# Second layer of a two-layer GNN: own rows turned by VectorE in the first layer and loaded by feature, normalised rows gathered

### Which function is being tuned?

```python
h = jnp.maximum(_layernorm(x, axis=-1), 0.0)
# layer 0, R = 3 relations
out = h @ W_self + b_self
for r in range(3):
    agg = segment_sum(h[src] * (edge_type == r)[:, None], dst)
    out = out + jnp.maximum((h + agg) @ W1[r] + b1[r], 0.0) @ W2[r] + b2[r]
x = x + out
h = jnp.maximum(_layernorm(x, axis=-1), 0.0)
# layer 1: edges and self loops, dinv = 1 / sqrt(degree)
z = h @ W_gcn
agg = segment_sum(z[src] * (dinv[src] * dinv[dst])[:, None], dst) + b_gcn
x = x + agg @ W_dense + b_dense
```

### Which lines change?

`mid` loses its four extra values. In layer 0, one block behind, ScalarE normalises the finished rows (with dinv in the scale) into `hn`; they are stored as rows in `normed`, and VectorE turns them in 32 x 32 squares into `turned`, which goes to DRAM by feature. GpSimd adds the last bias to the residual there (`finish`), before `mid` is stored. In layer 1 the transposes of `aggregate1` and the activations of `own1` are gone. The turned block is loaded, and VectorE adds it to the four banks behind the gathered sums. Gathered rows come from `normed` and need no activation but the split. The SBUF tensors are laid out anew.

```diff
     x_blocks, out_blocks = in_blocks(x), in_blocks(out)
 
-    mid = nc.dram_tensor("mid", [N, XW], F32, kind="Internal").ap()
-    mid_blocks = in_blocks(mid)
...
+
+    turned_dram = nc.dram_tensor("turned", [NB * D, BN], F32, kind="Internal").ap()
+    turned_blocks = turned_dram.rearrange("(b c p) n -> b p c n", c=KC, p=128)
 
     def tail_rows(a, j):
...
@@ -267,11 +271,11 @@
                 act.wait_ge(self.var_ready, b + 1)
                 act.activation(self.root[:, :], self.v[:, :], ACT.Sqrt).then_inc(self.root_ready, 1)
 
-            def relu_on_scalar(self, act, b, rows):
+            def relu_on_scalar(self, act, b, to, rows, nodes_of=range(J)):
                 act.wait_ge(self.norm_ready, b + 1)
-                for j in range(J):
-                    act.activation(rows[:, j, :], rows[:, j, :], ACT.Relu, bias=self.shift[:, j:j + 1],
-                                   scale=self.y[:, j:j + 1]).then_inc(self.ready, 1)
+                for j in nodes_of:
+                    act.activation(to[:, j, :], rows[:, j, :], ACT.Relu, bias=self.shift[:, j:j + 1],
+                                   scale=self.scale[:, j:j + 1]).then_inc(self.ready, 1)
 
         def split_product(pe, bank, stationary, moving, start, stop):
...
-                    def load_tail(to, source, width, signal, n):
+                    def load_tail(to, source, signal, n):
                         for j in range(1, len(TAIL)):
-                            sp.dma_start(to[0:TAIL[j], j, 0:width], tail_rows(source, j)).then_inc(tail_in, 16)
+                            sp.dma_start(to[0:TAIL[j], j, :], tail_rows(source, j)).then_inc(tail_in, 16)
                         sp.wait_ge(tail_in, 16 * (len(TAIL) - 1) * n)
-                        sp.dma_start(to[0:TAIL[0], 0, 0:width], tail_rows(source, 0)).then_inc(signal, 16)
-
-                    def store(b):
-                        sp.wait_ge(outs.norm_ready, b + 1)
+                        sp.dma_start(to[0:TAIL[0], 0, :], tail_rows(source, 0)).then_inc(signal, 16)
+
+                    def keep(b):
+
+                        sp.wait_ge(outs.ready, J * (b + 2))
+                        sp.dma_start(normed_blocks[b], hn[:, :, :]).then_inc(normed_out, 16)
+                        sp.wait_ge(finished, b + 1)
                         sp.dma_start(mid_blocks[b], res[:, :, :]).then_inc(stored, 16)
                         sp.wait_ge(stored, 16 * (b + 1))
 
+                    def store_turned(b, rows):
+
+                        sp.wait_ge(turned_made, J * (b + 2))
+                        block_rows = turned_dram[bass.ds(D * b, D), :]
+                        for q in range(Q):
+                            sp.dma_start(block_rows[:, q * 128:(q + 1) * 128].rearrange("(k i) n -> i k n", i=SQ),
+                                         rows[SQ * q:SQ * (q + 1), :, :, :].rearrange("i k a n -> i k (a n)"))\
+                                .then_inc(turned_out, 16)
+
                     def load1(b, slot):
                         sp.dma_start(res1[slot][:, :, :], mid_blocks[b]).then_inc(res_in1[slot], 16)
+
+                    def load_turned1(b, slot):
+                        sp.dma_start(turned1[slot][:, :, :], turned_blocks[b]).then_inc(turned_in1[slot], 16)
 
                     for i, a in enumerate((dst, edge_type, src)):
...
+                    sp.wait_ge(gt_stored, 16)
                     load(res, 0, res_in)
-                    with sp.Fori(0, NB - 2) as b:
-                        sp.wait_ge(t_done, 2 * (b + 1))
-                        load(h, b + 1, x_in)
-                        store(b)
-                        load(res, b + 1, res_in)
+                    for b in (1, 2):
+                        sp.wait_ge(t_done, 2 * b)
+                        load(h, b, x_in)
+                    with sp.Fori(1, NB - 3) as b:
+                        keep(b - 1)
+                        load(res, b, res_in)
+                        sp.wait_ge(t_done, 2 * (b + 2))
+                        load(h, b + 2, x_in)
+                        store_turned(b - 1, turned)
+                    keep(NB - 4)
+                    load(res, NB - 3, res_in)
                     sp.wait_ge(t_done, 2 * (NB - 1))
-                    load_tail(h, x, D, x_in, 1)
-                    store(NB - 2)
-                    load_tail(res, x, D, res_in, 2)
+                    load_tail(h, x, x_in, 1)
+                    store_turned(NB - 4, turned)
+                    keep(NB - 3)
+                    load(res, NB - 2, res_in)
+                    store_turned(NB - 3, turned)
+                    keep(NB - 2)
+                    load_tail(res, x, res_in, 2)
+                    store_turned(NB - 2, turned)
                     sp.wait_ge(z_done, STEPS * NB - KC)
                     sp.wait_ge(g_ready, KC * R * NB)
                     sp.dma_start(gt_whole[:, :, :].rearrange("p k n -> p (k n)"), gcn_t_dram).then_inc(fuse_in, 16)
+                    sp.wait_ge(normed_out, 16 * NB)
+                    sp.wait_ge(turned_out, 16 * Q * NB)
                     sp.dma_start(dense_whole[:, :, :], w_dense.rearrange("(k p) n -> p k n", p=128)).then_inc(fuse_in, 16)
+                    sp.wait_ge(z_done, STEPS * NB)
+                    load_turned1(0, 0)
                     sp.wait_ge(c_done, J * (STEPS * NB - KC + 2))
                     load1(0, 0)
                     for j, k in enumerate(TAIL):
-                        sp.wait_ge(evacuated, J * NB + j + 1)
-                        sp.dma_start(tail_rows(mid, j)[:, 0:D], res[0:k, j, 0:D]).then_inc(stored_rows, 16)
-                    sp.wait_ge(outs.norm_ready, NB)
-                    sp.wait_ge(stored_rows, 16 * len(TAIL))
-                    with nc.allow_non_contiguous_dma(reason="four values to a row"):
...
+                    load_turned1(1, 1)
                     load1(1, 1)
-                    sp.wait_ge(rows1[R - 1].gathered, 16)
+                    sp.wait_ge(finished, NB)
...
-                                sp.dma_start(tail_rows(out, j), res1[i][0:k, j, 0:D]).then_inc(stored1[i], 16)
+                                sp.dma_start(tail_rows(out, j), res1[i][0:k, j, :]).then_inc(stored1[i], 16)
                             sp.wait_ge(stored1[i], 16 * (turn + len(TAIL)))
                             return
+                        if left > 3:
...
+
+                    def finish(b):
+
+                        pool.wait_ge(outs.ready, J * (b + 2) if b is not NB - 1 else J * NB + len(TAIL))
+                        pool.wait_ge(biases_copied, 2)
+                        pool.tensor_tensor(res[:, :, :], res[:, :, :],
+                                           bias2[:, :].unsqueeze(1).to_broadcast([P, J, D]), ALU.add).then_inc(finished, 1)
 
                     gather(0, True)
                     gather(1)
-                    pool.wait_ge(gt_stored, 16)
-                    pool.memset(res[:, :, D:XW], 0.0).then_inc(cleared, 1)
-                    with pool.Fori(0, NB - 1) as b:
+                    gather(2)
+                    gather(3, residual_of=0)
+                    gather(4)
+                    with pool.Fori(1, NB - 1) as b:
                         gather(R * b + 2)
-                        residual(b)
-                        gather(R * b + 3, degrees_of=b)
+                        finish(b - 1)
+                        gather(R * b + 3, residual_of=b)
                         gather(R * b + 4)
                     gather(R * NB - 1)
+                    finish(NB - 2)
                     residual(NB - 1)
-                    degrees(NB - 1)
 
...
                                 .then_inc(rows1[tile].gathered, 16)
-
-                    def add_bias(b, place, tiles=J):
-                        pool.wait_ge(h_ready1, J * b + tiles)
-                        to = res1[place % RES]
-                        for j in range(tiles):
-                            pool.tensor_tensor(to[:, j, 0:D], to[:, j, 0:D], bias2[:, :], ALU.add).then_inc(biased1, 1)
 
                     def body1(b, turn, i, left):
                         if left > 2:
                             gather1(b + 2, i + 2)
                         if left > 1:
-                            add_bias(b + 1, i + 1, J if left > 2 else len(TAIL))
                             for r in range(R):
                                 more1.on_gpsimd(pool, rounds, R * (b + 1) + r, (u_ready, KC * (b + 2)), last_row)
...
-                    pool.wait_ge(stored, 16 * (NB - 1 + len(TAIL)))
+                    pool.wait_ge(normed_out, 16 * (NB + len(TAIL)))
                     gather1(0, 0)
                     gather1(1, 1)
-                    pool.wait_ge(biases_copied, 2)
-                    pool.wait_ge(u_ready, KC)
-                    add_bias(0, 0)
+                    finish(NB - 1)
                     for r in range(R):
                         more1.on_gpsimd(pool, rounds, r, (u_ready, KC), last_row)
...
@@ -711,10 +750,16 @@
```

(150 more changed lines are left out.)

49 lines of the change are left out of this document (24 added, 25 removed).

### What did one profiled run look like?

How to read it: one execution, slowest core, us unless ns; L and a number is a source line. 1 busy time by engine, 2 the same in 40 slices (tenths; PEclk the granted TensorE clock), 3 DMA queues, 4 the chain that set the end, 5 groups by cost and what they waited for, 6 DMA issues and landing times.

```text
span 1943.2 us, 26704 instructions
## 1 busy us (share of the span) xinstructions
PE 1907.6 (98%) x8592; PEld 1575.5 (81%) x8592; DVE 1411.7 (73%) x2771; ACT 835.0 (43%) x1408; POOL 356.6 (18%) x385
## 2 busy tenths in 40 slices
PE   7899999999999999999999999999999998999999
PEld 5678888888888888888888888888888886888887
DVE  6786677776767767667777676776766766788886
ACT  4434343343443433434334344343343446555553
POOL 1101101011010110110101101011011014755552
PEclk9999999999999999999999999999999999999999
DMA  5302202012021020210201201102011024455453
GB/s 181 117 6 71 73 7 73 31 44 72 7 74 69 12 74 5 70 71 8 73 28 49 74 7 73 68 11 74 7 70 63 5 74 135 150 183 170 165 167 117
DMA packets 67830, 137.36 MB, mean 71 GB/s; under 512 B 7227, under 2 KB 7243, under 8 KB 67424
## 3 DMA queue, kind: packets, MB, share of 16 engines
q1 hardware_dynamic: 58038, 115.34, 16.7%
q0 software_dynamic: 9600, 20.59, 3.8%
q10 hardware_dynamic: 42, 0.02, 0.0%
HBM read 104.76 MB, written 42.17 MB: 76 GB/s over the span
## 4 chain that ended last, share of the span: by engine, by line
PE 93%; DVE 4%; ACT 1%; issue 1%; DMA 1%; SPq 0%; POOL 0%; DVEq 0%; POOLq 0%; ACTq 0%
PE out_bank L279 18%; PE out_bank L280 18%; PE out_bank L281 18%; PE hid_bank L279 11%; PE hid_bank L281 10%; PE hid_bank L280 10%; PE sum_bank L1158 3%; PE sum_bank L1292 1%; PE hid_bank L1292 1%; PE hid_bank L1285 1%; PE sum_bank L1285 1%; DVE w_lo L380 1%; DVE ht L867 1%; PE out_bank L1321 1%; DVE hid_lo L899 0%
## 5 line engine op out<-in xcount | busy, mean ns | idle before, releaser
L279 PE MATMUL hid_bank<-g_hi,w_hi 128*128 128x512 f32 (+1 forms) x960 | 369.6, 385 | 2.5 <-issue 1.3
L279 PE MATMUL out_bank<-w_hi,hid_hi 128*128 128x512 f32 x936 | 366.4, 391 | 5.7 <-DVE hid_lo L899 5.0
L899 DVE TENSOR_TENSOR hid_lo<-hid_bank,hid_hi 128x512 fp32r<-128x512 f32 x236 | 162.9, 690 | 287.4 <-ACT hid_hi L706 231.4
L280 PE MATMUL hid_bank<-g_lo,w_hi 128*128 128x512 f32 (+1 forms) x960 | 369.3, 385 | 0.0
L281 PE MATMUL hid_bank<-g_hi,w_lo 128*128 128x512 f32 (+1 forms) x960 | 369.2, 385 | 0.0
L280 PE MATMUL out_bank<-w_lo,hid_hi 128*128 128x512 f32 x936 | 364.8, 390 | 0.0
L281 PE MATMUL out_bank<-w_hi,hid_lo 128*128 128x512 f32 x936 | 364.6, 390 | 0.0
L702 ACT ACTIVATE hid_bank<-hid_bank,b_col 128x512 f32<-128x512 f32 x240 | 157.3, 655 | 235.3 <-PE hid_bank L281 235.1
L590 POOL COPY index<-slots_sb 128x1 int32 (+1 forms) x60 | 11.3, 188 | 1299.3 <-DVE rows_xr L188 1271.0
L696 ACT ACTIVATE g_hi<-sum_bank 128x512 fp32r<-128x512 f32 x240 | 141.2, 600 | 240.4 <-DVE sum_bank L886 240.4
L867 DVE STREAM_TRANSPOSE ht<-h 32x512 f32<-32x512 f32 x304 | 213.5, 702 | 4.5
(11 more groups left out here) (203 smaller groups left out, 2627.4 us busy)
## 6 DMA issues: line engine op xcount, KB each, us to landing
mid<-res SPq DMA_DIRECT2D x19, 1032.0 KB, 4.6
res<-mid SPq DMA_DIRECT2D x19, 1032.0 KB, 5.8
h<-in_x SPq DMA_DIRECT2D x19, 1024.0 KB, 7.2
res<-in_x SPq DMA_DIRECT2D x19, 1024.0 KB, 5.3
out<-res SPq DMA_DIRECT2D x19, 1024.0 KB, 4.6
w_whole<-in_L_gnn_W SPq DMA_DIRECT2D x6, 1024.0 KB, 14.2
dense_first<-in_L_gnn_W_dense SPq DMA_DIRECT2D x1, 1024.0 KB, 7.8
ws_whole<-in_L_gnn_W_self SPq DMA_DIRECT2D x1, 1024.0 KB, 10.0
```

The costliest lines, as they stand in the source:

```text
L279: pe.matmul(bank, s_hi, m_hi, start=start, stop=False)
L280: pe.matmul(bank, s_hi, m_lo, start=False, stop=False)
L899: dve.tensor_tensor(lo, hid_bank[s % 2][:, 0:BN], hi.bitcast(F32), ALU.subtract)\
```

### How fast was the old version?

| what | before |
|---|---|
| time, median of 3 runs | 1945.31 us (1942.18 to 1947.94) |
| time of the profiled execution | 1944.71 us |
| its span | 1943.2 us |
| TensorE matmul busy | 1907.6 us (98%) |
| VectorE busy | 1411.7 us (73%) |
| ScalarE busy | 835.0 us (43%) |
| GpSimd busy | 356.6 us (18%) |
| DMA, mean | 71 GB/s, 137.36 MB |
| share of TensorE in the chain that ended last | 93% |

### What was predicted before the run?

The prediction took TensorE to bound both layers. From 1945.3 us it subtracted 31.3 for transposes and added 2.8 for open adds and 1 for inserted pieces, giving 1918 us, range 1909 to 1932 us.

### Faster or slower?

The edit cost 1.6% of the run time.

The changed kernel takes 1976.54 us (median of 6 runs, 1975.64 to 1978.15) against 1945.47 us before, measured beside it. The ratio is 1.0161, with a 95% interval of 1.0148 to 1.0174: 1.6% slower. The profiled execution has a span of 1976.6 us, against 1943.2 us.

The account below looks back on a forecast made before the run.

Parts of the forecast that it names:

- TensorE bounds both layers, and only its transposes leave its queue, worth 31.3 us behind block 0: Layer 1: removing TensorE's transposes, 1.67 us a block, saves 18 x 1.67 + 1.25 = 31.3 us; block 0's bring nothing.
- The load and VectorE's four adds fit in layer 1: Layer 1: 2.8 us of adds fit a block of some 13.6 us; 1 MB load raises DMA share 0.53 to about 0.8.
- VectorE's added transposes in layer 0 cost little: Layer 0: four VectorE transposes a block, about 0.7 us each, on 56.6 us busy of 79, cost little.
- The inserted pieces of layer 0 cost 1 us in all: Layer 0: relu, copy and hid_lo take about 2 us against about 5.4 us of other matmuls; 1 us allowed in all.
- a gain in layer 1: Layer 1: VectorE loses the waits that GpSimd's bias adds cause it; no separate size given.
- VectorE's four adds lie open at the start of layer 1 and cost 2.8 us: Start of layer 1, block 0: four added VectorE adds, about 0.69 us each, lie open and cost 2.8 us more.
- The strongest way to the other side: Layer 0: added work crowds full stretches; TensorE waits 1.8 us for hid_lo in 19 blocks, 34 us, near 1951; slower 0.06.

### Why was the prediction wrong?

The prediction was 1918 us (1909 to 1932), faster; the kernel takes 1976.5 us, 1.6% slower than before. The main cause is where the change puts GpSimd's addition of the last bias. In layer 0 it runs for 4.6 us while VectorE has to split the gathered rows into their high and low part, and this operation of two SBUF inputs, 0.69 us long, takes 2.60 us; at the start of layer 1 it takes 5.50 us. With the addition cut to four columns the kernel took 1938.7 us, 37.9 us less. The second part is 1.5 us of ScalarE's work, the second pair of activations that normalise the finished rows, set ahead of the work that prepares the same gathered rows. With these activations put behind the gathered rows and the addition whole the kernel took 1949.8 us, 26.7 us less. With both edits it took 1920.3 us, 1.2% faster than the kernel before, and TensorE waited for nothing in the middle of layer 0; but that kernel leaves most of the last bias out, and no kernel that computes everything was faster than the one before.

Point by point:

- *TensorE bounds both layers, and only its transposes leave its queue, worth 31.3 us behind block 0.* Right. From the first sum of layer 1 to the end the kernel takes 279.8 us, before 310.4: 30.6 us less (a block takes 13.6 us, before 15.4), although the first block waits 4.6 us for u_lo (the low part of its sums) and not 2.6.
- *The load and VectorE's four adds fit in layer 1.* Right. The DMA share is 0.74 (predicted about 0.8), and TensorE is idle there only in that first wait.
- *VectorE's added transposes in layer 0 cost little.* Right: with each of them cut to one 32 x 32 square the kernel took the same 1976.5 us.
- *The inserted pieces of layer 0 cost 1 us in all, because relu, copy and hid_lo take 2 us of the 5.4 us that TensorE leaves them.* This is the step that failed: layer 0 takes 53.6 us more, 2.76 us in each of 18 blocks and the rest in the last. I added durations and compared them with the slack of one product, hid_lo (the low part of a hidden chunk). The path that broke was another, the gathered rows' split, the own rows' statistics and g_lo for the third relation's sums, which had about 1 us to spare (the split ends 3.3 us later against TensorE's products, and TensorE's gaps there are 2.2 us). With the addition short and the activations late layer 0 takes 1548.8 us, 1.2 us more than before, which is what the 1 us allowed for. GpSimd's addition appeared only in the sentence on the other side, as 5 us of more work, and its effect on VectorE's durations was not counted. I knew of that effect: the prediction counts it as a gain in layer 1, where the bias adds go. The kernel before shows its size there, in 1660 to 1900 us (busy us, mean ns):

```profile
L188 DVE TENSOR_TENSOR rows_xr<-rows_y,rows_xr 64x512 fp32r<-64x512 f32 x45 | 71.0, 1579 | 31.3 <-ACT rows_xr L206 30.9
```

  The same operation takes 690 ns in layer 0 before. An addition moved from layer 1 to layer 0 takes this with it. In layer 1 VectorE's wait was covered by TensorE's products (TensorE was busy in all of these 240 us), in layer 0 it was not.
- *VectorE's four adds lie open at the start of layer 1 and cost 2.8 us.* About right: they stand behind the first block's sums, and the wait for u_lo there grew by 2.0 us.
- *The way into layer 1, which the prediction leaves as it was.* It had no term for the stretch from the last sum of layer 0 to the first of layer 1, and it grew by 10.0 us, from 41.4 to 51.4. The trace shows three pieces. The gather of the first rows is issued 38.6 us behind the last sum and not 35.3; 1.6 us of this is TensorE's clock, granted at 0.57 in 1666 to 1670 us, shortly behind a wait of 2.1 us, and at 1.00 in the whole of this stretch in the kernel before (8 matmuls at 0.43 us instead of 0.23 us). The gathered block is used 6.5 us after its issue at 1684.01 us, where it was 3.8 us before (1626.75 to 1630.51). From there to the first sum it takes 6.3 us and not 2.3: the split takes 4.8 us longer, and one activation is gone. With the addition short and the activations late, and the same dip of the clock, the stretch is 46.3 us, so the collision is 5.1 us of it. Just ahead of the gather two loads of 1 MB are issued now (1681.97 and 1682.43 us), where it was one; that they slow the gather was not tried.
- *The strongest way to the other side: TensorE waits 1.8 us a block for hid_lo, 1951 us.* The direction was right and the place and the reason were not: the waits are at the sums, and VectorE is held up and not full (74% busy).

The rule behind it is in the Trainium skill, in the page "SBUF — State Buffer", section "Who interferes with whom": a VectorE instruction with two SBUF inputs contends with a GpSimd instruction that reads SBUF, one with a single SBUF input does not (outside VectorE's two-port modes), and whichever issues first goes through while the other blocks. This case's trace agrees on who contends: the split (two SBUF inputs) ends 0.56 us after the addition each time that it is held up, while hid_lo, with its other input in PSUM, keeps 0.69 us. It does not agree on the order, as far as recorded starts tell it: at the start of layer 1 the split started 0.4 us ahead of the addition and still ended after it. The page also lists tensor_scalar among the operations that can take the shared ports. With the late activations and the whole addition, a tensor_scalar of 128 x 4 elements took 1.97 us under the addition, and 0.17 us without, which agrees.

The parts don't add: the short addition brings 37.9 us and the late activations 26.7, together 56.2 and not 64.6. Both undo the same collision in layer 0, one by its length, the other because GpSimd starts only when the activations are through.

### What carries over to other kernels?

When work moves to GpSimd, or from one stage to another on it, look for the VectorE operations that will run beside it and have two inputs in SBUF (or are tensor_scalar ones), and price them as waiting for its end; busy shares (here VectorE 74%, GpSimd 16%) don't show that. Test the slack of every path into the bounding engine and not only the most frequent one: the path that broke was walked once in a block and had 1 us to spare. Order within an in-order engine can be worth as much as the work: putting 1.5 us of ScalarE's work two steps later brought 26.7 us with every instruction kept.

### What did the runs show that I had not expected?

- VectorE's two 128 x 512 transposes in 32 x 32 squares took 1.29 us, and 2.6 us of them a block cost nothing measurable in an engine that is 74% busy.
- Waits of 2.2 us in the middle of a block were followed by a further gap of 0.33 us some 20 us later in the same block, 6 us over the kernel. It went only when the waits ahead of it were gone.
- In the collision at the start of layer 1 the split of the gathered rows started at 1691.18 us, 0.4 us ahead of the addition (1691.60), and still ended after it, at 1696.68 us. The recorded starts don't tell which of the two will wait.
- Several GpSimd operations in a row can hold up one of VectorE through all of them. In layer 1 of the kernel before, the split that started at 1869.76 us, 0.24 us ahead of the first of four additions of 1.3 us, took 5.82 us and ended 0.56 us after the last. Elsewhere VectorE's split got in between two of the additions (1.84 us at 1838.95 us).
